# Transformer layer on eight cores: the opening stretch (layer norm, K, Q and V projections) issued in another order, with three projection buffers in place of two

## The edit

The opening stretch computes the same things in another order. While block 1 and block 2 are normalised, TensorE's queue now holds work that does not need them: V projections of the preceding block stand there, and for block 1 three K heads are projected side by side, a quarter of the channels at a time. A third `psk` buffer and a third `tmpk` buffer are added (the latter lies in the buffer of the weights of query head 3, whose load waits for the projections' end). Each quarter's sums run ahead of its squares, the squares come in two halves, and `scale` waits for the sums alone. The third block of x is fetched only after V's weights have landed, and the three small tables are fetched later than before. In the first unit of attention the Q projection's 16 matmuls are spread over other steps, and the wait for V moves behind the second score step. The diff leaves out the later part of the reordered ScalarE and VectorE queues.

```diff
-    tmpk = [at(f"tmpk{i}", 128, 512, F32, S0 + 8 * KB + 2 * KB * i)
-            for i in range(2)]
+    tmpk = [at(f"tmpk{i}", 128, 512, F32,
+               S0 + (8 + 2 * i) * KB if i < 2 else LO + 12 * KB)
+            for i in range(3)]
...
-        @block.scalar
-        def _(a):
-            a.dma_start(out=small[:], in_=small_h).then_inc(small_in, 16)
-            a.dma_start(out=identf[:], in_=ident_h).then_inc(ident_in, 16)
-            a.dma_start(out=emask[:], in_=emask_h).then_inc(emask_in, 16)
...
-                g.wait_ge(pre_mm, 18)
+                g.wait_ge(pre_mm, 19)
...
+                if w == W_Q + 3:
+                    g.wait_ge(pre_out, 22)
...
-        pre = [(0, 0), (1, 0), (2, 0), (3, 0), (Q0, 0), (Q1, 0),
-               (0, 1), (1, 1), (2, 1), (3, 1), (Q0, 1), (Q1, 1),
-               (0, 2), (1, 2), (2, 2), (3, 2), (Q0, 2), (Q0, 3),
-               (0, 3), (1, 3), (2, 3), (3, 3)]
+        pre = ([(o, b) for b in range(2) for o in (0, 1, 2, 3, Q0, Q1)] +
+               [(0, 2), (1, 2), (2, 2), (3, 2), (Q0, 2),
+                (0, 3), (Q0, 3), (1, 3), (2, 3), (3, 3)])
...
-                nc.psum_tensor(f"psk{i}", [128, 512], F32)) for i in range(2)]
+                nc.psum_tensor(f"psk{i}", [128, 512], F32)) for i in range(3)]
...
-                        sync.wait_ge(x_sq, k - NX + 1)
+                        sync.wait_ge(x_sq, 2 * (k - NX + 1))
+                    if k == 8:
+                        sync.wait_ge(wv_in[3], 16)
...
+                sync.dma_start(out=identf[:], in_=ident_h).then_inc(ident_in, 16)
+                sync.dma_start(out=emask[:], in_=emask_h).then_inc(emask_in, 16)
...
-                    t.wait_ge(x_sq, k + 1)
-                    for cc in range(4):
-                        c = 4 * q + cc
+                    for c in range(4 * q, 4 * q + 4):
                         x0 = c * T + b * 512
-                        t.matmul(psS[:], ones128[:], xn1[:, x0:x0 + 512],
-                                 start=(c == 0), stop=(c == NC_ - 1))
+                        last = t.matmul(psS[:], ones128[:], xn1[:, x0:x0 + 512],
+                                        start=(c == 0), stop=(c == NC_ - 1))
+                    if q == 3:
+                        last.then_inc(x_mean)
+                    for c in range(4 * q, 4 * q + 4):
+                        t.wait_ge(x_sq, 2 * k + c % 4 // 2 + 1)
                         last = t.matmul(psSS[:], ones128[:],
-                                        sq[k % 2][:, cc * 512:(cc + 1) * 512],
+                                        sq[k % 2][:, c % 4 * 512:
+                                                  (c % 4 + 1) * 512],
                                         start=(c == 0), stop=(c == NC_ - 1))
                     last.then_inc(x_sums)
...
-                def project(*obs):
-                    for o, b in obs:
-                        n = n_pre[o, b]
+                def part(o, b, q):
+                    n = n_pre[o, b]
+                    if q == 0:
                         tile_in(t, o)
-                        if n >= 2:
-                            t.wait_ge(pre_out, n - 1)
+                        if n >= 3:
+                            t.wait_ge(pre_out, n - 2)
+                    t.wait_ge(xn_done, 4 * b + q + 1)
+                    for c in range(4 * q, 4 * q + 4):
+                        x0 = c * T + b * 512
+                        last = t.matmul(psk[n % 3][:],
+                                        tile(o)[:, c * 128:(c + 1) * 128],
+                                        xn1[:, x0:x0 + 512],
+                                        start=(c == 0), stop=(c == NC_ - 1))
+                    if q == 3:
+                        last.then_inc(pre_mm)
+                def project(o, b):
                     for q in range(4):
...
+                        part(o, b, q)
...
-                project((0, 0), (1, 0))
+                part(0, 0, 0)
                 statistics(4)
+                part(0, 0, 1)
+                part(1, 0, 0)
+                part(1, 0, 1)
+                part(0, 0, 2)
+                part(1, 0, 2)
                 statistics(5)
-                project((2, 0))
+                part(0, 0, 3)
+                part(1, 0, 3)
+                project(2, 0)
                 statistics(6)
-                project((3, 0))
+                project(3, 0)
                 statistics(7)
-                project((Q0, 0))
                 norm(t, 0)
-                project((Q1, 0))
-                project((0, 1))
+                project(Q0, 0)
+                project(Q1, 0)
                 norm(t, 1)
-                project((1, 1))
+                for q in range(4):
+                    for kv in range(3):
+                        part(kv, 1, q)
+                norm(t, 2)
+                project(3, 1)
+                values(0)
+                values(1)
+                norm(t, 3)
                 statistics(8)
                 statistics(9)
-                norm(t, 2)
-                project((2, 1))
+                values(2)
                 statistics(10)
-                project((3, 1))
+                values(3)
+                project(Q0, 1)
                 statistics(11)
-                project((Q0, 1))
-                norm(t, 3)
-                project((Q1, 1))
-                values(0)
+                project(Q1, 1)
+                values(4)
                 norm(t, 4)
-                values(1)
+                values(5)
+                values(6)
                 norm(t, 5)
-                values(2)
-                values(3)
-                project((0, 2))
-                project((1, 2))
+                values(7)
+                project(0, 2)
                 statistics(12)
+                project(1, 2)
                 statistics(13)
-                project((2, 2))
+                project(2, 2)
                 statistics(14)
-                project((3, 2))
+                project(3, 2)
                 statistics(15)
-                project((Q0, 2))
+                project(Q0, 2)
+                values(8)
                 norm(t, 6)
-                values(4)
+                values(9)
+                values(10)
                 norm(t, 7)
-                for j in range(5, 12):
-                    values(j)
-                project((Q0, 3))
-                project((0, 3))
-                project((1, 3))
+                values(11)
+                project(0, 3)
+                project(Q0, 3)
+                project(1, 3)
                 norm(t, 8)
-                project((2, 3))
+                project(2, 3)
                 norm(t, 9)
-                project((3, 3))
+                project(3, 3)
                 for j in range(12, 16):
                     values(j)
...
-                    a.activation(sq[k % 2][:], xst[k % NX][:],
-                                 AF.Square).then_inc(x_sq)
+                    for half in range(2):
+                        cs = slice(half * 1024, (half + 1) * 1024)
+                        a.activation(sq[k % 2][:, cs], xst[k % NX][:, cs],
+                                     AF.Square).then_inc(x_sq)
...
-                    a.wait_ge(x_sums, 4 * b + 4)
+                    a.wait_ge(x_mean, b + 1)
...
+                squares(0)
+                a.dma_start(out=small[:], in_=small_h).then_inc(small_in, 16)
+                for k in range(1, 4):
                     squares(k)
                 scale(0)
-                a.wait_ge(consts_dve, 3)
                 squares(4)
                 squares(5)
...
-                for k in range(4):
+                for k in range(3):
...
+                cast_x(3)
                 variance(0)
-                for k in range(4):
-                    normalise(k)
-                for k in range(4, 8):
-                    cast_x(k)
-                for kv in range(KVH):
-                    rotated(kv, 0)
+                normalise(0)
+                cast_x(4)
+                normalise(1)
+                normalise(2)
+                cast_x(5)
+                normalise(3)
+                rotated(0, 0)
                 pre_square(0)
+                cast_x(6)
+                rotated(1, 0)
+                rotated(2, 0)
+                cast_x(7)
                 variance(1)
+                rotated(3, 0)
                 normalise(4)
-                normalise(5)
+                pre_largest(0)
                 rotated(Q0, 0)
                 pre_square(1)
-                normalise(6)
-                pre_largest(0)
-                normalise(7)
-                cast_x(8)
+                normalise(5)
                 rotated(Q1, 0)
                 pre_square(2)
+                normalise(6)
+                pre_largest(1)
+                normalise(7)
...
+        FILL_0 = [0, 8, 3, 3, 2, 0, 0, 0]
+        def fill(u):
+            return FILL_0 if u == 0 else FILL
...
-                t.wait_ge(v_out, NT)
-                t.wait_ge(v_ones, 1)
```

(123 more changed lines are left out.)

## The computation

```python
x = x + attn(layernorm(x), wq, bq, wk, bk, wv, bv, wo, bo)
x = x + ffn(layernorm(x), proj1, proj1_bias, proj2, proj2_bias)

# attn: q, k, v = projections of the normalised x
q = q * cos + rotate_half(q) * sin      # cos and sin are indexed by the head here
k = k * cos + rotate_half(k) * sin
p = softmax(q @ k.T * 128**-0.5 + tril_of_ones)
out = (p @ v) @ wo.T + bo
# ffn: gelu(x @ proj1.T + b1) @ proj2.T + b2 (the gate's result is discarded)
```

## The kernel as it stood

| what | value |
|---|---|
| time, median of 3 runs | 2951.76 us (2951.15 to 2954.69) |
| the profiled execution's own time | 2950.07 us |
| its span on the slowest core (the 8 cores: 2944.5 to 2948.5) | 2948.5 us |
| TensorE matmul busy | 2857.0 us, 97% of the span |
| VectorE busy, ScalarE busy | 835.0 us, 831.4 us (28% each) |
| chain that ended last | TensorE 93%, VectorE 2%, issue 2%, DMA 1%, ScalarE 1% |
| last K, Q or V projection of the opening stretch, by the chain | ends about 217.5 us after the start |

### One profiled run, no edit

The page is one execution under the profiler, slowest core; times in us unless marked ns, Lnnn a source line. Parts: engine busy times, 40 slices in busy tenths (PEclk is TensorE's granted clock), DMA queues, the critical chain, the costliest instruction groups (busy, mean ns, idle before and its releaser), DMA issues.

```text
span 2948.5 us, 40976 instructions; the slowest of 8 cores (2944.5 to 2948.5 us)
## 1 busy us (share of the span) xinstructions
PE 2857.0 (97%) x16028; PEld 1423.7 (48%) x16352; DVE 835.0 (28%) x1358; ACT 831.4 (28%) x772; POOL 167.7 (6%) x320
## 2 busy tenths in 40 slices
PE   6989999999998999999999999999999999999999
PEld 2436665666665444444444444444444444444444
DVE  4425556565553567301001001001001001001001
ACT  4427777777777111200100100100100100100100
POOL 1000000000000000000000000000000000000000
PEclk9999999999999999999999999999999999999999
DMA  9200000000005469444444444469544444444465
GB/s 247 73 8 16 9 16 9 16 15 9 16 9 147 76 135 222 72 79 76 74 79 72 79 79 77 75 135 229 93 78 77 74 79 78 74 78 78 73 113 129
DMA packets 61673, 233.83 MB, mean 79 GB/s; under 512 B 6832, under 2 KB 7088, under 8 KB 59440
## 3 DMA queue, kind: packets, MB, share of 16 engines
q0 software_dynamic: 44928, 163.60, 35.1%
q1 hardware_dynamic: 13824, 58.73, 5.9%
q10 hardware_dynamic: 2736, 8.86, 0.8%
HBM read 369.57 MB, written 25.17 MB: 134 GB/s over the span
## 4 chain that ended last, share of the span: by engine, by line
PE 93%; DVE 2%; issue 2%; DMA 1%; ACT 1%; DVEq 0%; SPq 0%; ACTq 0%
PE psD L1241 30%; PE psSS L1262 15%; PE psS L1262 15%; PE psD L1111 7%; PE pv L852 7%; PE sc L813 7%; PE psQ L830 6%; PE psk L464 2%; PE psvt L480 2%; DMA xst<-x_t 1%; ACT pr L918 1%; PE psN L359 1%; DVE pr L932 1%; PE psT L869 1%; DVE xn L658 0%
## 5 line engine op out<-in xcount | busy, mean ns | idle before, releaser
L1241 PE MATMUL psD<-xb,w_bf 128*128 128x512 bf16 x4016 | 881.1, 379 | 4.2
L1241 PEld LDWEIGHTS psD<-xb,w_bf 128*128 128x128 bf16 x4096 | 400.4, 98 | 484.0 <-issue 0.6
L1280 ACT ACTIVATE hblk<-psD,small_s 128x1024 bf16<-128x1024 f32 x128 | 142.5, 1113 | 1504.4 <-PE psD L1241 1504.3
L1262 PE MATMUL psS<-hblk,w_bf 128*128 128x512 bf16 x2006 | 449.8, 379 | 2.2
L1262 PE MATMUL psSS<-hblk,w_bf 128*128 128x512 bf16 x2006 | 449.8, 379 | 2.2
L852 PEld LDWEIGHTS pv<-v,pr 128*128 128x128 bf16 x4096 | 271.2, 97 | 123.7 <-issue 22.8
L852 PE MATMUL pv<-v,pr 128*128 128x129 bf16 x4096 | 320.5, 220 | 10.2 <-DVE on L966 9.7
L1262 PEld LDWEIGHTS psS<-hblk,w_bf 128*128 128x128 bf16 x2048 | 200.2, 98 | 241.8
L1262 PEld LDWEIGHTS psSS<-hblk,w_bf 128*128 128x128 bf16 x2048 | 200.1, 98 | 241.9
L918 ACT ACTIVATE pr<-sc,up_b 128x1024 bf16<-128x1024 f32 x256 | 282.1, 1113 | 109.0 <-PE sc L813 90.0
L1305 DVE TENSOR_TENSOR r1acc<-psS,r1acc 128x1024 f32<-128x1024 f32 x48 | 58.8, 1225 | 885.2 <-PE psS L1262 885.2
(11 more groups left out here) (99 smaller groups left out, 1175.1 us busy)
## 6 DMA issues: line engine op xcount, KB each, us to landing
w_bf<-p_t POOLq DMA_DIRECT2D x256, 512.0 KB, 5.1
xst<-x_t SPq DMA_DIRECT2D x16, 1024.0 KB, 14.1
w_bf<-wo_t POOLq DMA_DIRECT2D x32, 512.0 KB, 5.2
outT<-r1b SPq DMA_DIRECT2D x32, 512.0 KB, 7.2
w_bf<-wq_t POOLq DMA_DIRECT2D x16, 512.0 KB, 5.3
r1acc<-xT SPq DMA_DIRECT2D x16, 512.0 KB, 17.4
r1b<-xT SPq DMA_DIRECT2D x16, 512.0 KB, 8.4
r1T<-r1b ACTq DMA_DIRECT2D x16, 512.0 KB, 8.2
```

The source lines that it names most:

```text
L1241: last = t.matmul(psh[n % 2][:, ns * 512:(ns + 1) * 512], tile(w)[:, c * 128:(c + 1) * 128], xn2_cols(hf, c, ns), start=(c == 0), stop=(c ...
L1262: last = t.matmul(pso2[n % 2][:, ns * 512:(ns + 1) * 512], tile(w)[:, hc * 128:(hc + 1) * 128], hblk[:, o:o + 512], start=(hc == 0), stop= ...
L1280: a.activation(hblk[:, hc * TH:(hc + 1) * TH], psh[n % 2][:], AF.Gelu, bias=b1f[:, k:k + 1]).then_inc(h_gelu)
```

## Forecast, written ahead of the run

TensorE, busy almost without a gap beyond the opening stretch, was taken to bound the kernel, so time saved ahead of attention comes off the end: 15.9 + 6.1 + 2.3 + 1.5 - 4 = 22 us, giving 2930 us, range 2923 to 2940 us.

## On the chip

Change in run time: -1.0%.

| | before | after |
|---|---|---|
| time, median of 5 executions | 2952.48 us | 2923.46 us |
| time, median of the undisturbed ones | 2952.48 us (5) | 2921.85 us (3) |
| ratio after to before | | 0.9896, 95% interval 0.9881 to 0.9911 |
| span, slowest core (all 8 cores) | 2948.5 us (2944.5 to 2948.5) | 2920.3 us (2915.9 to 2920.3) |
| span, median of each die's four cores | 2945.2 and 2945.7 us | 2917.7 and 2918.2 us |

The account below looks back on a forecast made before the run.

Parts of the forecast that it names:

- the start of attention: First unit of attention: rearranging it should give 1 to 2 us, an estimate; 1.5 us in the sum.
- The step on V projections: Opening stretch: ready V projections of the preceding block are moved into TensorE's gaps during normalisation; no matmul is removed.
- the two later gaps: TensorE's idle time in the stretches 100 to 120 and 140 to 160 us: 3.2 and 6.6 us.
- the 10.0 us of the norms' waits: Norms wait 10.0 us for VectorE, part of the idle time, because the maximum stands between normalisations in VectorE's queue.
- block 1's rest: Block 1: TensorE still waits for normalised quarters, about 4 us with the slower clock behind it, subtracted from the gain.
- 15.9 us idle in three stretches: TensorE idles 6.1, 3.2 and 6.6 us at 60 to 80, 100 to 120 and 140 to 160 us; counted as gain.
- 6.1 us of lower clock: Lower granted clock with the stops, in those three stretches and the one after: 6.1 us, counted as gain.
- The 2.3 us for the third buffer: Opening stretch: a third buffer removes 2.3 us for which a projection waited for the rotation of an earlier one.
- stall TensorE by 28 us: Strongest adverse case: x's third block, held for V's weights, comes late; its statistics stall TensorE some 28 us; 2958 us.

## Afterwards

### Why the prediction was too cautious, and right only in part

The forecast was 2930 us, 22 us less than before. The ratio 0.9896 puts the change at 2951.76 x 0.0104 = 30.7 us (interval 26.3 to 35.1), which is 2921 us, just below the range of 2923 to 2940 us. Two steps failed. The sum put nothing for block 0's new order (undone alone, it costs 4.0 and 5.0 us) and for the order of the fetches (2.9 and 1.6 us), and only 1.5 us for the start of attention (some 3 us). And it credited the filled gaps to V projections, where the place of the norm matmuls was the cause.

**The main cause.** TensorE works through its queue in order, and in the kernel before its head often waited for VectorE, which was busy normalising, while ready work stood behind it. The change reordered the queues so that this ended, and the clock stayed up with it. The largest single piece was the place of the norm matmuls. Moving three of them in the kernel before, and nothing else, took the dies' median spans from 2945.2 and 2945.7 to 2934.5 and 2933.6 us, 11 to 12 of the 27.5 us by which the profiled executions differ (about 13 us by the times measured side by side). Putting one of them back in the kernel after, with the maximum it waits for one normalisation later, cost 10 and 12 us by the same measure. The Trainium skill ("Perfetto Trace Analysis", the section "Tensor Engine Instruction (MATMUL, LD_WEIGHTS)") says that TensorE's queue reorders only a little, by drawing weight loads ahead of running matmuls. The traces agree: V's matmuls stayed behind the waiting norm, 6.26 us in the kernel with one norm put back.

**The step on V projections was wrong.** The prediction said that the change fills the gaps by moving V projections of the preceding block into them. In the two later gaps V projections were there already, behind the norm; with three norms moved and no projection moved, TensorE was busy for 20.00 of 20 us in each stretch. The prediction had the 10.0 us of the norms' waits before it and named the cause in VectorE's queue, but then credited another part of the change. What V's earlier place does by itself was not tried.

**The idle time and the clock were sized well, block 1's rest partly by luck.** It counted 15.9 us idle in three stretches less 4 us for block 1, and 6.1 us of lower clock. After kept 3.9 us idle in block 1, none in the other two stretches, and a granted clock of 1.00 in all of them. But the 4 us stood for waits for normalised quarters, with a slower clock behind them. On all eight cores of after the idle time of block 1 is one norm's wait for its squares (2.1 us) and two waits for a rotation (0.9 us each); no projection of that block waits for a quarter, and the clock does not fall. VectorE's pace is close behind: on the core shown the fourth quarter was ready at 71.9 us, about when TensorE came to it. With block 1's three heads projected in turn instead of side by side by quarters, TensorE did wait for quarters, 4.9 us, and the spans were 9.6 and 7.7 us longer.

**The 2.3 us for the third buffer were about right, though the times do not show it.** With heads in turn, two buffers took 2930 us and three took 2928.6 to 2933.1 us, but the kernel before took 2 us less beside the first than beside the second. In the traces the waits for a rotation came back with two buffers (3.2 us), and the work from the first projection to the last V projection took about 2 us longer.

**What the sum left out made it too small.** It took no term for block 0, from 20 to 60 us. On the slowest cores TensorE's busy time there grew from 27.7 to 32.5 us, by 4.8 us, of which 2.3 us (40 to 60 us) are what it had booked to the buffer. Block 0's new order is the larger part of this: in before the first projection waited for two heads' weights,

```profile
PE psk L464 <- DMA wkbf<-wk_t: 8.2, 1, 8.2
```

and in the median of the cores it started at 32.8 us, in after at 28.4 us. Undoing that order lengthened the spans by 4.0 and 5.0 us. The old order of fetches lengthened them by 2.9 and 1.6 us. Holding x's third block back until V's weights have landed was feared to stall TensorE by 28 us; in after TensorE is busy for 20.00 of 20 us from 80 to 100 and again from 100 to 120 us, so that stall does not exist.

**The start of attention was under-sized.** The estimate was 1 to 2 us. In before TensorE stood still for 1.05 us, waiting for the last V block's copy, and 2.42 us for the first exponential; in after for 0.29 and 0.22 us, which is 3.0 us less. Behind that stop the clock was lower too. The 30 us from the end of the V projections, before and then after (length, busy time by engine, granted clock, DMA share, GB/s):

```profile
217.50:247.50 30.00, 26.30 (x208) 15.68 (x213) 11.36 (x22) 23.11 (x22) 0.53 (x1) 0.94 0.11 18
```

```profile
191.50:221.50 30.00, 29.46 (x250) 17.70 (x248) 12.19 (x24) 25.43 (x24) 0.53 (x1) 1.00 0.11 19
```

The missing share is 26.30 x 0.06 = 1.6 us, on every core of before, and nothing on any core of after. Not all of these 4.6 us arrive at the end: everything behind the last V projection is 3.2 us shorter in the median of the cores. This is read from the traces, not tried alone.

The pieces, each undone or done alone, add up: 11.4 (norms) + 8.6 (heads side by side) + 4.5 (block 0) + 2.2 (fetches) = 26.7 us, by the mean of the dies, against 27.5. With the 3.2 us behind the V projections that is 29.9, so that about 2 us are counted twice or lie in the spread of the cores. The third buffer's 2 us are not in this sum, and the squares in two halves and the sums ahead of them were not undone alone. What the sum lacked, 4.5 (block 0) + 2.2 (fetches) + 1.7 (the start of attention beyond 1.5) = 8.4 us, is about the 8.7 us by which the forecast of 22 us fell short of 30.7; with an interval of 26.3 to 35.1 us the close agreement is partly luck.

### What to carry to other kernels

When an in-order engine waits, look at what stands behind the waiting instruction before moving work into the gap: the gap may have work already, and the cure is to move one small instruction that waits back behind it. Where one engine prepares data piece by piece for another, let several consumers use each piece as it comes, and start the first as soon as its own inputs are there. Sum over every stretch of the part that is changed, also those whose stops are short, and take the lower clock behind each stop into the price.

### What the runs showed of the hardware

A stop costs more than its length. In the kernel with one norm put back, behind its stop of 6.26 us, the granted clock was 0.50, the 1.2 GHz level, for 4 us. The Trainium skill ("TensorE: Matmul & The Clock Gate", Part 1) describes a gate that halves the array's clock according to how busy it has been; the row agrees, at 0.50.

But stops of about equal length do not cost the same. In before a stop of 2.28 us ended at 48.09 us, and the next 3.5 us ran at 0.51. In after stops of 2.08 and 0.9 us end at 62.87 and 65.99 us, and the clock stays at 1.00 (before, then after; length, busy time by engine, granted clock, DMA share, GB/s):

```profile
48.00:51.50 3.50, 3.41 (x9) 1.24 (x10) 0.49 (x1) 0.00 (x0) 0.00 (x0) 0.51 0.98 256
```

```profile
53.50:62.80 9.30, 7.29 (x34) 3.14 (x32) 6.36 (x9) 5.10 (x8) 0.00 (x0) 1.00 0.87 146
62.80:66.00 3.20, 2.23 (x10) 0.84 (x11) 2.92 (x4) 0.00 (x0) 0.00 (x0) 1.00 0.16 31
66.00:75.00 9.00, 9.00 (x41) 3.86 (x41) 5.78 (x7) 1.75 (x3) 0.00 (x0) 1.00 0.99 281
```

Nor does the same stop cost the same on two cores. In this execution of before, core 3 stopped for 2.65 us at the same place, longer than the 2.28 us of the core shown above, and its clock stayed at 1.00 (the stop, with start, duration, line, work and the idle time before it, and then the stretch behind it):

```profile
46.88 3.61 PE L464 MATMUL psk<-xn,wkbf 128*128 128x512 bf16 x16 [2.65 <-DVE kbuf L668]
```

```profile
47.00:51.00 4.00, 4.00 (x20) 1.78 (x19) 0.29 (x1) 0.35 (x1) 0.00 (x0) 1.00 1.00 258
```

What decides it is not shown. So a lower clock should be read from the granted clock behind each stop, and not be charged to a stop by its length.
